# Order of row gathers and scatter-adds on GpSimd in the routed experts of a graph layer with a mixture of experts

### What is the reference?

```python
B, S, D, F, E, K = (8, 64, 256, 1024, 8, 2)
shared = gelu(x @ W1s + b1s) @ W2s + b2s
rw = jax.nn.softmax(x @ Wr, axis=-1)
topw, topi = jax.lax.top_k(rw, K)
topw = topw / jnp.sum(topw, axis=-1, keepdims=True)
mask = jnp.sum(jax.nn.one_hot(topi, E, dtype=topw.dtype) * topw[..., None], axis=-2)
h = gelu(jnp.einsum('bsd,edf->bsef', x, W1p) + b1p)
priv = jnp.einsum('bsef,efd->bsed', h, W2p) + b2p
routed = jnp.einsum('bsed,bse->bsd', priv, mask)
return shared + routed
```

### What was edited?

`rows_of(d + 4)` moves ahead of `landed(d - 1, 1)` in GpSimd's loop. The loop ends one tile earlier (the count that VectorE writes is the number of tiles less 3), and the last three tiles are handled by adds alone, outside the loop. With 29 tiles, counted from 0, the last gather is that of number 29 instead of 30; both lie past the last tile, and the transposes go up to number 29.

```diff
@@ first_tiles (VectorE)
-        link(nc.vector.tensor_scalar(need_f[0:1, 0:1], ends[at_][0:1, E - 1:E], 2.0, None, ALU.subtract))
+        link(nc.vector.tensor_scalar(need_f[0:1, 0:1], ends[at_][0:1, E - 1:E], 3.0, None, ALU.subtract))
@@ routed_block (GpSimd)
-            all_but_two = pool.value_load(counts_i[0:1, 2 * EXPERTS:2 * EXPERTS + 1], min_val=LEAST * EXPERTS - 2,
-                                          max_val=TILES - 2)
+            all_but_three = pool.value_load(counts_i[0:1, 2 * EXPERTS:2 * EXPERTS + 1], min_val=LEAST * EXPERTS - 3,
+                                            max_val=TILES - 3)
@@
-            with pool.Fori(1, all_but_two) as d:
+            with pool.Fori(1, all_but_three) as d:
+                rows_of(within(d + 4, TILES + 1))
                 landed(d - 1, 1)
-                rows_of(within(d + 4, TILES + 1))
                 add(d, 0)
                 landed(d, 0)
                 add(d, 1)
-            for d in range(2):
-                landed(all_but_two + (d - 1), 1)
-                add(all_but_two + d, 0)
-                landed(all_but_two + d, 0)
-                add(all_but_two + d, 1)
-            landed(all_but_two + 1, 1)
-            pool.wait_ge(rows_in, (all_but_two + 4) * SUB * 16)
+            for d in range(3):
+                landed(all_but_three + (d - 1), 1)
+                add(all_but_three + d, 0)
+                landed(all_but_three + d, 0)
+                add(all_but_three + d, 1)
+            landed(all_but_three + 2, 1)
+            pool.wait_ge(rows_in, (all_but_three + 4) * SUB * 16)
```

### What did one profiled run look like?

How to read it: one execution, slowest core, us unless ns; L and a number is a source line. 1 busy time by engine, 2 the same in 40 slices (tenths; PEclk the granted TensorE clock), 3 DMA queues, 4 the chain that set the end, 5 groups by cost and what they waited for, 6 DMA issues and landing times. The chain is left out here.

```text
span 1229.6 us, 30947 instructions
## 1 busy us (share of the span) xinstructions
PE 1057.9 (86%) x8929; PEld 928.0 (75%) x8929; DVE 753.6 (61%) x1842; ACT 728.0 (59%) x2353; POOL 614.9 (50%) x645
## 2 busy tenths in 40 slices
PE   3789889889988999885888999979999998899952
PEld 2567777777767777774667999979999898789952
DVE  6567666777777766663776754445755765566522
ACT  3778888888888888882567444434444444243320
POOL 4077777777777777770000355323443444444432
PEclk9979999999999999997997999979999999899985
DMA  4233333333334433344446332132433443332212
GB/s 155 100 108 108 108 111 107 109 110 107 111 108 109 110 108 111 108 130 150 156 172 215 98 117 86 55 119 67 112 67 80 113 106 72 73 74 44 40 30 22
DMA packets 91911, 125.57 MB, mean 102 GB/s; under 512 B 29278, under 2 KB 70670, under 8 KB 91712
## 3 DMA queue, kind: packets, MB, share of 16 engines
q0 software_dynamic: 31792, 67.29, 22.3%
q1 hardware_dynamic: 56128, 54.01, 14.3%
q10 hardware_dynamic: 3920, 3.41, 0.8%
HBM read 98.30 MB, written 26.36 MB: 101 GB/s over the span
## 5 line engine op out<-in xcount | busy, mean ns | idle before, releaser
L568 ACT ACTIVATE hots<-hot,sh_st 128x64 f32<-128x64 f32 x1568 | 385.0, 334 | 0.2 <-issue 0.2
L711 PE MATMUL psY<-prod,hots 128*64 128x128 f32 x2352 | 280.8, 277 | 0.0
L707 PE MATMUL psY<-prod,hots 128*64 128x256 f32 x784 | 221.7, 403 | 51.4 <-DVE prod L615 51.4
L711 PEld LDWEIGHTS psY<-prod,hots 128*64 128x64 f32 x2352 | 257.3, 138 | 0.0
L543 POOL DMA_INDIRECT x_wlo<-h_tab,src_sb x224 | 214.2, 956 | 70.1 <-issue 70.1
L1737 ACT ACTIVATE q_hf<-q_psA,x_b 128x256 f32<-128x256 f32 x232 | 110.3, 475 | 224.8 <-PE q_psA L1282 221.5
L543 POOL DMA_INDIRECT rows<-h_tab,src_sb x168 | 161.0, 959 | 51.2 <-issue 51.2
L1873 PE MATMUL q_psB<-x_whi,q_hhi 128*128 128x256 f32 x464 | 136.2, 293 | 27.4 <-DVE q_hlo L1785 20.4
L1682 POOL DMA_INDIRECT out_rows<-q_ob,q_index x58 | 98.5, 1698 | 114.4 <-DMA out_rows<-q_ob,q_index 66.9
L707 PEld LDWEIGHTS psY<-prod,hots 128*64 128x64 f32 x784 | 83.4, 136 | 90.3 <-DVE prod L615 89.3
L1282 PE MATMUL q_psA<-q_xhi,x_whi 128*128 x464 | 134.5, 290 | 17.9 <-DVE q_xlo L1775 17.9
(11 more groups left out here) (212 smaller groups left out, 2248.6 us busy)
## 6 DMA issues: line engine op xcount, KB each, us to landing
x_raw<-in_w SPq DMA_DIRECT2D x18, 1024.0 KB, 5.7
x_wlo<-h_tab,src_sb POOLq DMA_INDIRECT x224
x_sb<-in_x SPq DMA_DIRECT2D x5, 640.0 KB, 5.5
h_tab<-x_sb ACTq DMA_DIRECT2D x5, 640.0 KB, 3.2
u_x<-in_x SPq DMA_DIRECT2D x5, 640.0 KB, 7.3
xnew_d<-u_x SPq DMA_DIRECT2D x5, 640.0 KB, 3.4
xn_d<-u_xn SPq DMA_DIRECT2D x5, 640.0 KB, 4.9
s_xnew<-xnew_d SPq DMA_DIRECT2D x5, 640.0 KB, 5.9
```

What stands on the lines that cost most here:

```text
L568: ins = nc.scalar.activation(hots[p][:, c, n, :], hot[p][:, c, :], ACT.Copy, scale=sh_st[p][:, 4 * c + n:4 * c + n + 1])
L707: nc.tensor.matmul(psY[p][0:SPAN, 0:FEAT], hots[p][:, c, 0, :], prod[p][:, c, 0:4, :].rearrange("p a u -> p (a u)"), start=(c == 0), stop= ...
L711: ins = nc.tensor.matmul(side[:, k::3 - k, :][:, 0:2, :], hots[p][:, c, k + 1, :], prod[p][:, c, 4::k + 1, :][:, 0:2, :], start=(c == 0 an ...
```

### How long did it take before?

| what | value |
|---|---|
| median of three runs | 1230.52 us (1230.43 to 1232.03) |
| profiled execution, its own time | 1231.6 us |
| profiled execution, span | 1229.6 us |
| PE busy | 1057.9 us (86%) |
| DVE busy | 753.6 us (61%) |
| ACT busy | 728.0 us (59%) |
| POOL busy | 614.9 us (50%) |
| chain that ended last: DMA of the adds (out_rows) | 19% of the span |
| routed part | about 804 us to the end of the span |

### What was expected?

The prediction took GpSimd to pace the kernel's routed part. It summed 5 us from the loop and 10 us net from the tail to 15 us off 1230.5, forecasting 1215.5 us, range 1202 to 1226.

### What happened to the run time?

The kernel now needs 2.4% less time.

The changed kernel took 1200.61 us (median of four runs, 1198.31 to 1204.11) against 1230.47 us for the kernel before (four runs, 1230.39 to 1232.03): ratio 0.9757, 95% interval 0.9732 to 0.9782. It is 30 us faster; 15 us were forecast, and the forecast range ended at 1202 us.

A forecast was written before the change was run, and what follows sets the result against it.

The forecast's parts named there:

- GpSimd paces the routed part: Routed part: GpSimd sets the pace, 8.18 us from one tile's second add to the next tile's first; shorter turns shorten the span.
- The tail: End of the routed part: without the unneeded last gathers, VectorE's release comes 11.9 us earlier; net gain 10 us.
- The delay that the prediction set against it: Tail: the last gather that stays delays the preceding adds by up to 2 us.
- the late release eats the gain: Loop: VectorE's buffers are freed only after the gathers, so turns take 8.05 us against 8.18; 5 us taken for 25 tiles.
- The index copies were put at 2.2 us: Loop: index copies can start 1.78 us plus about 0.4 after the add is issued; copies and gathers need 3.81.
- The rival that was named: Loop: late landing, exposed overhead and late transposes add 0.7 us to 25 turns, 1238 us; slower by over 0.2%: 0.09.

### Why the size was wrong and the direction right

**The main cause.** The kernel went from 1230.47 to 1200.61 us. The change has two parts whose gains add up. Ending the loop one tile earlier took away a gather that no real tile needed and that waited 12.45 us for TensorE: alone it gave 1221.46 us, where the kernel before, run beside it, took 1233.96. Putting the gathers ahead of the landing gave 1213.26 us alone in the same comparison. In the loop the time from a tile's second add to the next tile's first fell from 8.27 us to 6.90 on average of 25 tiles. GpSimd now writes the gathers while the add lands, and not after it. VectorE's buffers are still freed about when the add lands (4.74 us after the add's start, 4.34 before), and from there to the next add it is 2.16 us instead of 3.93.

**That GpSimd paces the routed part: right.** With the same work on all other engines, shorter turns of GpSimd took 21 us out of the loop, and TensorE's busy time in 1100 to 1150 us rose from 46.37 to 49.61 us of 50. In 900 to 1150 us TensorE now stands idle for 7.8 us of 250, so it is nearly the limit there as well.

**The tail, forecast as 10 us net: right.** From tile 25's first add to the last add it was 52.6 us before and is 41.0, 11.5 us less; with the count alone changed it was 41.4. The delay that the prediction set against it is in the turn ahead of the tail, which waits for TensorE's transposes and takes 8.04 us, where the loop's average is 6.90; but the same turn took 7.89 us before, so against the kernel before it cost 0.15 us and not 2.

**That in the loop the late release eats the gain, 8.05 us a turn against 8.18: wrong, and this is the step that failed.** The prediction read GpSimd's program as one line: first both gathers are written, then the landing is seen and VectorE's result buffers are freed, then 2.06 us until the next add. The last term was right, 2.09 us in the turn shown. By that sum the release comes 6.0 us after the second add. It came after 4.19 us in the turn shown, 0.15 us before the second gather itself started, and after 4.74 us on average; in 24 of 25 turns it came before the second gather was over. That is 1.25 us a turn, 31 us over the loop, where the turns gained 34 and the forecast had 5.

With the release forced behind the gathers by one small copy and a wait for it, it came 5.94 us after the add on average, the turns took 8.09 us, and the kernel took 1233.37 us, no faster than before (1233.96 beside it; 1.000, 0.998 to 1.002). The same copy and wait ahead of the gathers left the release at the landing, and from the first add to the end it was 359.8 us, in the changed kernel 359.1. That 8.09 us meets the forecast 8.05 is in part luck: the copy and the wait are some 0.5 us of it, so a release in program order without them would have made turns of about 7.6 us (an estimate), as the index copies also start earlier than was forecast. By that estimate the release that overtakes the gathers is worth 17 of the 34 us that the turns won, and without it the loop would have kept some 4 of its net 21.

The Trainium skill states how a release can overtake a gather in "Perfetto Trace Analysis", section "DMA Instruction — SWDGE (GPSIMD)": once such a DMA is pushed into the hardware wait queue, the sequencer is ready to fetch and decode the next instruction. The trace agrees, with the release 0.15 us ahead of the start of the gather that precedes it in the program.

**A smaller miss in the same sum.** The index copies were put at 2.2 us after the second add; in 19 of the 25 turns they start 1.0 to 1.35 us after it, while the add's own 1.6 to 1.9 us are still running. They take 0.89 us there instead of 0.30, so of about 1 us some 0.4 are left. In the changed kernel this gains little by itself, as the next add waits for VectorE's results and not for the gathers.

**What no step foresaw.** First adds took longer to issue, about 3.2 us instead of 1.63 in ten of 25 tiles, and the time from a tile's first add to its second rose from 126.2 us to 139.2 in sum. That gave back 13 of the 34 us won in the turns from second add to first. An add now starts some 2.1 us after VectorE began the results, in the middle of other VectorE work than before. With VectorE's casts replaced by two-input operations, first adds of over 3 us went from one to nine in the old order (sum 148.5 us, and the kernel 1257.81 us against 1235.63 beside it), and in the new order the sum did not fall (141.9). So VectorE's work changes how long an add takes to issue, and the casts are not needed for that; by what way stays open, as one of the adds with the same VectorE operations beside it took 1.63 us. The Trainium skill, "SBUF — State Buffer", section "Who interferes with whom", says that VectorE and GpSimd share one pair of ports, and that casts in a two-port mode and, against GpSimd's reads, operations with two inputs in SBUF contend for it. It infers that a two-input operation leaves the writing of descriptors alone; the eight more slow adds that came with two-input operations alone go against that, at least for indirect adds. No run here tells which port or read it was.

**The rival that was named** (late releases and transposes make each turn 0.7 us longer, 1238 us) did not come: its late release is the failed step.

### What carries over to other kernels?

A semaphore increment behind a GpSimd DMA in the program was not behind it in time here: look up when the waiting engine really starts before charging a release with the DMAs ahead of it. Where one queue both fetches for later tiles and waits for stores, put the fetches into the wait, and look for the last, unneeded fetches, whose wait for another engine holds up the final stores. Before moving a GpSimd DMA to another moment, look at what VectorE runs there.

### What did the runs show of the hardware?

- GpSimd's release was seen by VectorE 0.15 us before the start of a gather that stands ahead of it in the program, and in 24 of 25 turns before the end of it. Index copies began 1.24 us after an indirect add whose issue took 1.81 us.
- The same indirect add of 128 rows mostly took 1.6, 2.0, 3.2 or 4.0 us to issue. In the kernel before, a replacement on VectorE alone raised the number of first adds over 3 us from one to nine.
- Within a dependent pair, an add started about 4.8 us after the one ahead of it where its issue took 1.6 us, and 6.35 where that took 3.2: all that an issue is longer is lost to the next add.
